# G of a CIN tower as two 64-row matmuls with a column of ones, and x0 transposes behind G

**Trace summary.** How to read it: one execution, slowest core, us unless ns; L and a number is a source line. 1 busy time by engine, 2 the same in 40 slices (tenths; PEclk the granted TensorE clock), 3 DMA queues, 4 the chain that set the end, 5 groups by cost and what they waited for, 6 DMA issues and landing times.

```text
span 1173.6 us, 17780 instructions
## 1 busy us (share of the span) xinstructions
PE 1120.8 (96%) x4468; PEld 783.3 (67%) x4468; DVE 1016.6 (87%) x1596; ACT 907.7 (77%) x3205; POOL 359.5 (31%) x292
## 2 busy tenths in 40 slices
PE   0689999999999999999999999999999999999999
PEld 0257666766767767676767767666766876666656
DVE  4369999999997699999998679999999789999970
ACT  3068888888886689798887568888888678889961
POOL 7888888332406024060715106052000000000000
PEclk9999999999999999999999999999999999999999
DMA  6864333323435233232344513333333523312020
GB/s 230 179 145 99 76 82 77 79 75 88 91 101 130 80 92 80 77 77 71 83 109 108 138 53 82 73 80 74 77 108 95 150 67 77 72 37 84 1 108 1
DMA packets 63677, 105.75 MB, mean 90 GB/s; under 512 B 10673, under 2 KB 19761, under 8 KB 62674
## 3 DMA queue, kind: packets, MB, share of 16 engines
q1 hardware_dynamic: 47170, 85.55, 28.5%
q10 hardware_dynamic: 8208, 16.86, 4.9%
q0 software_dynamic: 8192, 2.11, 1.8%
HBM read 100.28 MB, written 4.20 MB: 89 GB/s over the span
## 4 chain that ended last, share of the span: by engine, by line
PE 80%; ACT 7%; issue 5%; DVE 4%; POOL 3%; DMA 1%; DVEq 0%; SPq 0%; ACTq 0%
PE acc L603 18%; PE y_act_ps L670 13%; PE y_act_ps L674 12%; PE y_act_ps L672 12%; ACT batch_sb L411 6%; PE small_ps L651 5%; PE g_ps L636 4%; PE y_dve_ps L674 4%; PE y_dve_ps L670 4%; PE y_dve_ps L672 4%; POOL xg L330 3%; DVE batch_sb L550 2%; DVE part L520 1%; PE small_ps L630 1%; PE y_act_ps L692 1%
## 5 line engine op out<-in xcount | busy, mean ns | idle before, releaser
L411 ACT ACTIVATE batch_sb<-y_act_ps,x0t_sb 128x128 f32<-128x128 f32 x3072 | 823.2, 438 | 168.6 <-PE y_act_ps L674 164.6
L330 POOL DMA_INDIRECT xg<-in_table,rows_chunk x256 | 339.4, 1326 | 75.8 <-issue 73.6
L670 PE MATMUL y_act_ps<-w1h,x1h 128*128 128x512 f32 x768 | 354.2, 461 | 8.4 <-issue 5.2
L550 DVE SCALAR_TENSOR_TENSOR batch_sb<-y_dve_ps,x0t_sb,batch_sb 128x128 f32<-128x128 f32 x1024 | 286.6, 341 | 68.4 <-PE y_dve_ps L674 68.2
L674 PE MATMUL y_act_ps<-w1h,x1l 128*128 128x512 f32 x768 | 303.1, 395 | 0.0
L672 PE MATMUL y_act_ps<-w1l,x1h 128*128 128x512 f32 x768 | 302.1, 393 | 0.0
L603 PE MATMUL acc<-z,w_sb 128*128 128x512 f32 (+1 forms) x544 | 262.2, 603 | 11.5 <-DVE z L488 11.5
L570 DVE TENSOR_TENSOR acc<-acc,batch_sb 128x1536 f32<-128x1536 f32 x128 | 224.5, 1754 | 9.3 <-DVE batch_sb L550 2.0
L670 PEld LDWEIGHTS y_act_ps<-w1h,x1h 128*128 128x128 f32 x768 | 145.4, 189 | 88.9 <-issue 41.8
L488 DVE TENSOR_TENSOR z<-xi,xs 128x1024 f32<-128x1024 f32 (+1 forms) x144 | 166.3, 1155 | 26.7 <-DMA xs<-x_scratch 24.7
L520 DVE TENSOR_REDUCE part<-acc 128x128 f32<-128x1536 f32 x64 | 183.2, 2862 | 0.0
(11 more groups left out here) (54 smaller groups left out, 475.4 us busy)
## 6 DMA issues: line engine op xcount, KB each, us to landing
xs<-x_scratch SPq DMA_DIRECT2D x256, 256.0 KB, 4.0
w_sb<-in_w ACTq DMA_DIRECT2D x52, 256.0 KB, 3.4
g_sb<-in_w SPq DMA_DIRECT2D x2, 2048.0 KB, 15.0
xg<-in_table,rows_chunk POOLq DMA_INDIRECT x256
x_scratch<-xg SPq DMA_DIRECT2D x32, 128.0 KB, 3.3
xi<-x_scratch SPq DMA_DIRECT2D x32, 128.0 KB, 2.8
batch_sb<-in_w ACTq DMA_DIRECT2D x3, 1024.0 KB, 7.0
xs<-x_scratch SPq DMA_DIRECT2D x16, 128.0 KB
```

Of the source, the lines that this page charges most:

```text
L330: nc.gpsimd.indirect_dma_start(out=xg[:, s, j * DIM:(j + 1) * DIM], out_offset=None, in_=table, in_offset=bass.IndirectOffsetOnAxis(ap=row ...
L411: last = nc.scalar.activation(batch_sb[:, b, i, n * H:(n + 1) * H], y_act_ps[i][:, n * H:(n + 1) * H], ACT.Copy, scale=scale_of(par, q, f))
L550: last = nc.vector.scalar_tensor_tensor(out=slot, in0=y_dve_ps[j % 2][:, n * H:(n + 1) * H], scalar=scale_of(par, q, f), in1=slot, op0=ALU ...
L670: nc.tensor.matmul(y_ps[:], x1h[:, par, cols], w1h[:, fs, :].rearrange("h f o -> h (f o)"), start=True, stop=False)
```

**Old kernel.**

- median of 3 runs: 1171.91 us (1170.0 to 1177.85)
- profiled execution: span: 1173.6 us
- PE busy: 1120.8 us (96%)
- DVE busy: 1016.6 us (87%)
- ACT busy: 907.7 us (77%)
- POOL busy: 359.5 us (31%)
- granted TensorE clock: 9 of 10 tenths or more in all slices
- chain of waits, PE's share: 80%
- ACT L411 waits for PE L674: 164.6 us
- PE weight load L670 waits for ACT L411: 23.1 us

**Reference program.**

```python
e = stack([tbl_f[ids[:, f]] for f in range(64)], axis=1)      # (512, 64, 16)
x = e; outs = []
for W, b in ((W0, b0), (W1, b1), (W2, b2)):                   # 128 outputs each
    z = einsum('bhd,bfd->bhfd', x, e).reshape(B, h * 64, 16)
    x = einsum('oc,bcd->bod', W, z) + b[None, :, None]
    outs.append(x.sum(axis=2))
h = concatenate(outs + [dense_ctx], axis=1)                   # (512, 400)
h = maximum(h @ W_top1 + b_top1, 0)
h = maximum(h @ W_top2 + b_top2, 0)
y = h @ W_top3
```

**Change tried.** G of a quarter becomes two matmuls of 64 rows each (4 samples, K = 64), one into `g_ps`, one into `small_ps`. `x0bd` has 4 blocks of 65 columns; the 65th is a column of ones, so G carries the sum over d of x2 as a 65th field, and ScalarE takes it from `g_sb` once per group. ScalarE copies G in two halves. The L630 matmuls are gone. Because `small_ps` now also holds a half of G, the x0 transposes wait for the last copy of G. The positions of G, its copies, the block-diagonal products and the transposes are new, and the order of the last chunk too.

```diff
--- before.py
+++ after.py
@@ -71,14 +71,17 @@
 ITEM_AFTER = {1: 0, 6: 1, 11: 2, 16: 3, 22: 4, 29: 5, 37: 6, 44: 7, 51: 8}
-G_AFTER = {20: 0, 25: 1, 30: 2, 34: 3}
-X0T_AFTER = 29
+HB = GPQ // 2
+GF = FIELDS + 1
+HP = P // 2
+G_AFTER = {16: 0, 20: 1, 24: 2, 28: 3}
+X0T_AFTER = 33
 W2_AFTER = [40 + 3 * p // 2 for p in range(W2P)]
 MAKE_ITEM_AFTER = {1: 3, 2: 4, 4: 5, 5: 6, 7: 7, 9: 8, 11: 0, 12: 1, 14: 2}
-MAKE_BD_AFTER = {1: (0,), 3: (1,), 5: (2,), 6: (3,)}
-COPY_G_AFTER = {5: 0, 6: 1, 7: 2, 8: 3}
-COPY_X0T_AFTER = 7
+MAKE_BD_AFTER = {1: (0,), 3: (1,), 4: (2,), 5: (3,)}
+COPY_G_AFTER = {4: 0, 5: 1, 6: 2, 7: 3}
+COPY_X0T_AFTER = 8
 X1_AFTER = 12
 SPLIT_X1_AFTER = 13
 X3_AFTER = 15
@@ -119,7 +122,7 @@
         const_sb = sb("const_sb", [P, GPQ + P + 2])
-        mask = const_sb[:, 0:GPQ]
+        mask = const_sb[:, 0:HB]
         ident = const_sb[:, GPQ:GPQ + P]
         vmax = const_sb[:, GPQ + P:GPQ + P + 1]
         voff = const_sb[:, GPQ + P + 1:GPQ + P + 2]
@@ -142,8 +145,8 @@
         part = sb("part", [P, H])
         x2t = sb("x2t", [P, 2, NQ, H])
         b1_sb = sb("b1_sb", [P, H])
-        x0bd = sb("x0bd", [P, 2, GPQ, FIELDS])
-        g_sb = sb("g_sb", [P, FIELDS, GB])
+        x0bd = sb("x0bd", [P, 2, HB, GF])
+        g_sb = sb("g_sb", [P, GF, GB])
         sums = sb("sums", [P, 3, BATCH])
         M1, M2 = TOP1 // P, TOP2 // P
         params_sb = sb("params_sb", [P, 3 + M1 + 2 * M2])
@@ -153,7 +156,7 @@
         bias_sums = sb("bias_sums", [P, 3])
         ids_sb = acc[:, 0, 0:NCHUNK * GATHERS].bitcast(I32)
-        w1_raw = g_sb
+        w1_raw = g_sb[:, 0:FIELDS, :]
         w0b_sb = batch_sb[:].rearrange("p a b n -> p (a b n)")[:, 0:(T0 - 1) * H]\
             .rearrange("p (t o) -> p t o", o=H)
@@ -176,10 +179,10 @@
         y_dve_ps = [pb(f"y_dve_ps_{i}", [P, NC]) for i in range(2)]
         small_ps = pb("small_ps", [P, 512])
         x0t_ps = small_ps[:, 0:2 * P]
-        s2_ps = small_ps[:, 2 * P:2 * P + CB]
-        g_ps = pb("g_ps", [P, GPQ * FIELDS])
-
-        g_last_ps = [g_ps, acc0]
+        g_ps = pb("g_ps", [P, NC])
+
+        g_halves = [g_ps[:, 0:HB * GF], small_ps[:, 0:HB * GF]]
+        g_last_halves = [g_halves, [acc0[:, 0:HB * GF], y_dve_ps[1][:, 0:HB * GF]]]
         h1_ps = y_act_ps + y_dve_ps[0:1]
         h2_ps = [y_dve_ps[1], acc0]
         y_ps = g_ps[0:1, :]
@@ -220,8 +223,8 @@
         y_dve = sem("y_dve")
         x2_step = sem("x2_step")
         x0bd_ready = sem("x0bd_ready")
-        s2_done = sem("s2_done")
         s2_ready = sem("s2_ready")
+        x0bd_ones = sem("x0bd_ones")
         g_done = sem("g_done")
         g_ready = sem("g_ready")
         w2_used = sem("w2_used")
@@ -378,16 +381,17 @@
             def copy_g(g, c, q):
                 act.wait_ge(g_done, at(g, c, NQ, q + 1 - NQ))
-                bank = g_last_ps[q % 2] if isinstance(g, int) and GC * g + c == NCHUNK else g_ps
-                b = (c - 1) % GC * CB + q * GPQ
-                nc.scalar.activation(g_sb[:, :, b:b + GPQ].rearrange("p f b -> p b f"),
-                                     bank[:].rearrange("p (b f) -> p b f", f=FIELDS),
-                                     ACT.Copy).then_inc(g_ready, 1)
-
-            def copy_s2(g, c):
-
-                act.wait_ge(s2_done, at(g, c, 1, 0))
-                nc.scalar.activation(sums[:, 1, bass.ds(at(g, c, CB, -CB), CB)], s2_ps, ACT.Copy)\
+                halves = g_last_halves[q % 2] if isinstance(g, int) and GC * g + c == NCHUNK else g_halves
+                for half in range(2):
+                    b = (c - 1) % GC * CB + q * GPQ + half * HB
+                    last = nc.scalar.activation(g_sb[:, :, b:b + HB].rearrange("p f b -> p b f"),
+                                                halves[half].rearrange("p (b f) -> p b f", f=GF), ACT.Copy)
+                last.then_inc(g_ready, 1)
+
+            def copy_s2(g):
+
+                act.wait_ge(g_ready, NQ * GC * g + NQ * GC)
+                nc.scalar.activation(sums[:, 1, bass.ds(GB * g, GB)], g_sb[:, FIELDS, :], ACT.Copy)\
                     .then_inc(s2_ready, 1)
             def copy_x3(g):
@@ -417,9 +421,9 @@
                                 act.wait_ge(w2_used, W2P * g + p + 1)
                                 load_w2(p + W2RING)
                     if k != 0 and j in COPY_G_AFTER:
-                        if COPY_G_AFTER[j] == 0:
-                            copy_s2(g, c)
                         copy_g(g, c, COPY_G_AFTER[j])
+                        if c == GC and COPY_G_AFTER[j] == NQ - 1:
+                            copy_s2(g)
                     if k != NCHUNK - 1 and j == COPY_X0T_AFTER:
                         if k != 0:
                             act.wait_ge(x0bd_ready, at(g, c, NQ, 0))
@@ -439,9 +443,9 @@
                 n = W2RING * W2F
                 act.dma_start(w2_rest[:, (i - 1) * n:i * n, :], w2[:, i * n:(i + 1) * n, :])\
                     .then_inc(w2_rest_loaded[i - 1], 16)
-            copy_s2(NG - 1, GC)
             for q in range(NQ):
                 copy_g(NG - 1, GC, q)
+            copy_s2(NG - 1)
             copy_x3(NG - 1)
             for m in range(M1):
@@ -461,6 +465,9 @@
             dve.wait_ge(const_loaded, 16)
             nc.vector.tensor_scalar(rows_sb[:], ids_sb, vmax, voff, ALU.min, ALU.add).then_inc(rows_ready, 1)
+
+            for i in range(2):
+                nc.vector.tensor_copy(x0bd[:, i, :, FIELDS:GF], mask.unsqueeze(2)).then_inc(x0bd_ones, 1)
             dve.wait_ge(w0_loaded, 16)
             dve.wait_ge(w0b_loaded, 16)
@@ -532,9 +539,9 @@
                     dve.wait_ge(g_done, at(g, c, NQ, q - 1 - NQ))
                 col = q // 2 * FIELDS
                 nc.vector.tensor_tensor(
-                    x0bd[:, q % 2, :, :],
-                    x0t_sb[:, par, q % 2, col:col + FIELDS].unsqueeze(1).to_broadcast([P, GPQ, FIELDS]),
-                    mask.unsqueeze(2).to_broadcast([P, GPQ, FIELDS]), ALU.mult).then_inc(x0bd_ready, 1)
+                    x0bd[:, q % 2, :, 0:FIELDS],
+                    x0t_sb[:, par, q % 2, col:col + FIELDS].unsqueeze(1).to_broadcast([P, HB, FIELDS]),
+                    mask.unsqueeze(2).to_broadcast([P, HB, FIELDS]), ALU.mult).then_inc(x0bd_ready, 1)
             def chunk(g, c, k):
                 par = c % 2
@@ -612,6 +619,7 @@
                 mm.then_inc(x0t_done, 1)
             pe.wait_ge(const_loaded, 16)
+            pe.wait_ge(x0bd_ones, 2)
             transpose_x0(0, 1)
             for r in range(ITEMS):
                 use_item(0, -1, r)
@@ -622,19 +630,24 @@
                 par = (c - 1) % 2
                 last = isinstance(g, int) and GC * g + c == NCHUNK
-                bank = g_last_ps[q % 2] if last else g_ps
-                if q == 0:
-
-                    pe.wait_ge(x2_step, LAST_BLOCK + FOLDS if last else steps_before(g, c, 0, "fold1", done=True))
-                    for e in range(NQ):
-                        mm = nc.tensor.matmul(s2_ps[:, e * GPQ:(e + 1) * GPQ], x2t[:, par, e, :], mask,
-                                              start=True, stop=True)
-                    mm.then_inc(s2_done, 1)
-                elif not (last and q == 1):
+                halves = g_last_halves[q % 2] if last else g_halves
+                if last and q == 0:
+                    pe.wait_ge(x2_step, steps_before(NG - 1, GC - 1, NQ - 1, "fold1", done=True))
+                elif last and q == 1:
+                    pe.wait_ge(y_dve, BATCHES * NCHUNK)
+                elif last and q == NQ - 1:
+                    pe.wait_ge(x2_step, LAST_BLOCK + FOLDS)
+                if q == 0 and not last:
+                    pe.wait_ge(x2_step, steps_before(g, c, 0, "fold1", done=True))
+                if q > 0 and not (last and q == 1):
                     pe.wait_ge(g_ready, at(g, c, NQ, q - NQ - (1 if last else 0)))
                 pe.wait_ge(x0bd_ready, at(g, c, NQ, q + 1 - NQ))
-                nc.tensor.matmul(bank[:], x2t[:, par, q, :], x0bd[:, q % 2, :, :].rearrange("p b f -> p (b f)"),
-                                 start=True, stop=True).then_inc(g_done, 1)
+                for half in range(2):
+                    rows = slice(half * HP, (half + 1) * HP)
+                    mm = nc.tensor.matmul(halves[half], x2t[rows, par, q, :],
+                                          x0bd[rows, q % 2, :, :].rearrange("p b f -> p (b f)"),
+                                          start=True, stop=True)
+                mm.then_inc(g_done, 1)
             def use_w2(g, p):
@@ -680,6 +693,8 @@
                     if k != 0 and u in G_AFTER:
                         make_g(g, c, G_AFTER[u])
                     if k != NCHUNK - 1 and u == X0T_AFTER:
+                        if k != 0:
+                            pe.wait_ge(g_ready, at(g, c, NQ, 0))
                         transpose_x0((c + 1) % GC, g + (c + 1) // GC + 1)
                     if c == GC and u in W2_AFTER:
                         use_w2(g, W2_AFTER.index(u))
@@ -703,14 +718,15 @@
```

(13 more changed lines are left out.)

**Estimate beforehand.** The prediction took TensorE to set the pace, with the chain of waits running through it alone. Its terms summed as 1172 - 13 + 11 + 49 - 17 - 2 = 1200 us, range 1160 to 1225.

**After the run.** The edit cost 2.4% of the run time.

The changed kernel took 1201.8 us (median of 4 runs, 1200.0 to 1203.5) against 1171.6 us before: a ratio of 1.024, 95% interval 1.021 to 1.028, so 2.4% slower. The mean granted TensorE clock (1 is full speed) was 0.994 in the profiled execution before and 0.999 after.

What follows compares the result with a forecast made beforehand.

Steps and rivals of the forecast that it cites:

- the next G comes before ScalarE has copied the last one: New order of G and transposes: TensorE waits for ScalarE's copies, 3.3 us per chunk, 15 chunks, +49 us.
- The sum of 3.0 us: ScalarE's copy of G ends 1.75 + 1.2 us after TensorE starts the last matmul of the unit ahead.
- Removed small products: Sum-over-d products on TensorE's chain: 0.79 us per chunk goes, 16 chunks, -13 us.
- The G slot: G on TensorE: 0.86 us becomes about 1.03, including 0.38 for two changes of K; 64 times +0.17, +11 us.
- with partial overlap, since each half is two passes in program order: G's two 64-row halves on TensorE: new G about 1.03 us, within 0.82 to 1.25.
- Returned waits: TensorE's 23.1 us of waits for banks shrink because ScalarE catches up during the new waits; -17 us.
- The end: Tail of the kernel: G 0 to 2 leave the path behind the last fold, -2 us.
- The rival for the other side: Halves overlap fully, new waits replace old bank waits; 13, 3 and 2 us saved, 1154 us; faster by over 1%: 0.17.

**Why the prediction came out right.**

Forecast 1200 us, measured 1201.8 (1171.6 before). The main cause of the 30 us is the one predicted, a new wait of TensorE for ScalarE's copy of the G before, 44 us in the trace against 49 predicted. That the total came within 2 us is luck: one term was 13 us too high, another 17 us too low, and they nearly cancel.

- **Main cause: the next G comes before ScalarE has copied the last one.** Predicted: in the new order only two units of 0.69 us lie between the unit ahead of a copy and the next G, so TensorE waits 1.35 us at the second and fourth G of each chunk, not at the third (an item of 1.72 us lies between), and 0.6 us at the transposes; 49 us. (The copy's lag was given as 1.75 us; its rows have 1.83. The sum of 3.0 us stands.) The trace has 1.31, 1.28, none, and 0.30 to 0.40 us, 44.3 us in all. With every G two units later and the transposes one later (the kernel with wider gaps) the same kernel took 1156.5 us, 45 us less, and no such stall is left in its trace. The kernel before, with its single 128-row G but the new places, went from 1172 to 1230 us, with the same stalls, 43 us. That the block-diagonal products were late was ruled out: four buffers filled early left the time at 1204.9 us.
- **Removed small products: -13 us predicted, and seen.** They held TensorE for 0.80 us per chunk, 16 times. The kernel before with one product in place of the four spent 0.66 us less on them per chunk by its trace, 11 us. Its median fell by more, 12 to 20 us, since it also had shorter stops at the turns of the loop (2.9 us in all) and a higher clock (1.000 against 0.994 in the profiled executions, 7 us).
- **The G slot: +11 us predicted, about -2 measured.** The failed step is "with partial overlap, since each half is two passes in program order". The two halves ran fully side by side (starts within 10 ns, and the passes interleaved). The other part of the step held: changing between 128 and 64 rows and back costs 0.40 us (0.38 predicted), so the slot is 0.84 us against 0.87.
- **Returned waits: -17 us predicted, nothing measured.** The failed step is that ScalarE's catching up during the new stalls would spare TensorE later waits. TensorE's waits for ScalarE's banks were 23.1 us before and 25.2 us after. With the stalls taken out by wider gaps the time fell by 45 us, all of their 44.3 us, so they had spared nothing. Why was not tested.
- **The end: -2 us predicted, +1.6 measured.** The failed step is that G 0 to 2 leave the path behind the last fold (VectorE's last addition to x2). Only G 0 ran ahead of the fold's second step (1157.4 against 1158.5). G 1 and G 2 no longer need that step, but stand behind other products in TensorE's order and ran at 1160.1 and 1160.5; after them TensorE mostly waits while ScalarE makes six half copies in a row (1160.9 to 1163.8). From the last fold's second step to the end the kernel took 37.7 us before (1135.9 to 1173.6) and 39.3 us after. The kernel with wider gaps has the same last order and took 37.7 us (1114.6 to 1152.3), so the order by itself gave nothing. The 1.6 us are the clock, which fell in the changed kernel after those copies: the first 32 W2 products took 5.46 us, against 3.73 before and 3.84 with wider gaps.

Added up with measured terms: 44 - 13 - 2 + 2 = +31 us, against +30.2 by the medians.

The rival for the other side (the new waits only replace old ones, 1154 us) failed because the bank waits stayed and the new ones came on top. Its assumption of full overlap came true, and its 1154 us is close to what the change takes once the gaps are wide enough: 1156.5 us.

**What to carry to other kernels.**

- Where one engine's product and another's copy share a bank in turn, count the distance in the first engine's units: unit time times units between, against the copier's lag plus the copy. Here 1.6 us against 3.0; two units more turned +2.4% into -1.3%.
- Row groups pay only if the saved streaming exceeds the two changes of row mode (0.40 us here). One lone pair of 260 columns between 128-row matmuls breaks even (0.84 against 0.87 us). Pairs in a row should pay it once: where two follow each other at the end of the kernel, their passes start 0.22 us apart. No kernel that groups them was run.
- Many tiny matmuls are worth removing even when their busy time is 1% of the span: here 96 of them, 0.1 us apart, were 11 us.
- Before a difference of medians is put down to an edit, compare executions at the same granted clock: with one small product in place of four the medians were 19 us apart (1174.4 and 1155.5), the executions at full clock 14 us.

**What the runs showed of the hardware.**

Two fp32 matmuls on rows 0 to 63 and 64 to 127, into different banks, run truly at the same time: 563.33 and 563.34, and again 563.65 and 563.66. The Trainium skill, in "TensorE: Matmul & The Clock Gate", Part 3 (Measured speedup vs the span model), gives about 4 ns for the issue of each further tile. The starts here, listed to 10 ns, are one step apart or less and agree with it. Their passes came interleaved, half 0, half 1, half 0, half 1.

The granted clock can fall to half, the 1.2 GHz level, in the midst of a loop that keeps TensorE over 90% busy. In the kernel before it happened after a stop of 2.46 us, at which the loop turns (nothing that the profile shows was waited for). The second listing has windows: the stretch, its length, busy us and instructions of PE, PEld, DVE, ACT and POOL, then the granted clock, the DMA share and GB/s.

```profile
671.87 0.49 PE L670 MATMUL y_act_ps<-w1h,x1h 128*128 128x512 f32 x1 [2.46 <-issue]
```

```profile
673.00:674.00 1.00, 1.00 (x4) 0.58 (x3) 0.00 (x0) 1.00 (x5) 0.00 (x0) 0.70 0.00 0
674.00:675.00 1.00, 1.00 (x2) 0.00 (x0) 0.00 (x0) 1.00 (x5) 0.00 (x0) 0.50 0.03 8
```

It stayed at half until about 680. The profiled execution of the kernel with wider gaps had stops of 2.93 and 2.40 us at the same turns and kept 1.00 throughout. So the length of the stop alone doesn't decide it here, and what does stays open. In the changed kernel the fall came at the end, after TensorE had been busy for 2.00 us of 3.80:

```profile
1160.00:1163.80 3.80, 2.00 (x13) 1.02 (x12) 0.43 (x1) 2.90 (x6) 0.00 (x0) 1.00 0.99 418
1163.80:1166.00 2.20, 2.12 (x12) 2.12 (x13) 0.00 (x0) 0.34 (x2) 0.00 (x0) 0.62 0.48 197
```

The kernel with wider gaps has the same wait in its last chunk, with TensorE busy for 1.12 us of 3.00, and kept its clock; the next window (1120 to 1125) is at 1.00 too:

```profile
1117.00:1120.00 3.00, 1.12 (x8) 0.33 (x5) 0.42 (x1) 2.95 (x7) 0.00 (x0) 1.00 1.00 421
```
